# Graph GRU on one core: the state's turn between layers moves from DMA transposes to 32x32 block turns on VectorE carried through DRAM, with a skewed order of layers and inputs laid out beforehand

**Trace summary.** The page is one execution under the profiler, slowest core; times in us unless marked ns, Lnnn a source line. Parts: engine busy times, 40 slices in busy tenths (PEclk is TensorE's granted clock), DMA queues, the critical chain, the costliest instruction groups (busy, mean ns, idle before and its releaser), DMA issues.

```text
span 248.4 us, 4703 instructions
## 1 busy us (share of the span) xinstructions
PE 232.6 (94%) x1370; PEld 121.2 (49%) x1370; DVE 178.7 (72%) x380; ACT 183.0 (74%) x316; POOL 160.7 (65%) x185
## 2 busy tenths in 40 slices
PE   7759889999999999999999999999999999999971
PEld 4334345454455554545555545454555554545530
DVE  0985758698877578798866777889677565665754
ACT  3274897888888587988888669899887686867640
POOL 4344787759875758588976586688867656464320
PEclk9986999999999999999999999999999999999997
DMA  7990013464665425545536342335236242423113
GB/s 195 291 282 4 4 37 67 98 141 118 138 127 127 114 59 130 120 125 128 131 107 148 84 95 53 63 63 105 43 75 135 65 106 46 81 45 63 24 55 114
DMA packets 74156, 24.87 MB, mean 100 GB/s; under 512 B 48746, under 2 KB 74096, under 8 KB 74144
## 3 DMA queue, kind: packets, MB, share of 16 engines
q1 hardware_dynamic: 73616, 24.33, 42.8%
q0 software_dynamic: 128, 0.20, 0.3%
q10 hardware_dynamic: 400, 0.20, 0.3%
HBM read 8.98 MB, written 4.19 MB: 53 GB/s over the span
## 4 chain that ended last, share of the span: by engine, by line
PE 86%; DVE 7%; ACT 3%; POOL 1%; issue 1%; DVEq 0%; ACTq 0%; POOLq 0%
PE ps_r L297 8%; PE ps_z L298 8%; PE ps_r L301 8%; PE ps_z L297 8%; PE ps_z L301 8%; PE ps_r L298 8%; PE ps_u L349 4%; PE ps_n L387 4%; PE ps_u L350 4%; PE ps_n L389 4%; PE ps_n L388 4%; PE ps_n L297 4%; PE ps_n L301 4%; PE ps_n L298 4%; PE ps_turn L397 3%; PE ps_turn L306 1%
## 5 line engine op out<-in xcount | busy, mean ns | idle before, releaser
L732 POOL TENSOR_TENSOR kept<-z_sb,state 128x512 f32<-128x512 f32 x48 | 61.0, 1271 | 50.6 <-ACT z_sb L473 44.9
L636 DVE SCALAR_TENSOR_TENSOR ps_n<-z_sb,ps_n 128x512 f32<-128x512 f32 x48 | 33.4, 695 | 48.3 <-ACT ps_n L486 48.1
L486 ACT ACTIVATE ps_n<-ps_n,biases,back_scale 128x512 f32<-128x512 f32 x48 | 36.0, 750 | 38.8 <-PE ps_n L389 38.8
L479 ACT ACTIVATE r_sb<-ps_r,gate_bias,back_scale 128x512 f32<-128x512 f32 x48 | 37.1, 772 | 4.7 <-PE ps_r L301 4.7
L473 ACT ACTIVATE z_sb<-ps_z,gate_bias,back_scale 128x512 f32<-128x512 f32 x48 | 37.1, 773 | 0.0
L737 POOL TENSOR_TENSOR state<-state 128x512 f16<-128x512 f32 x32 | 37.0, 1156 | 0.0
L629 DVE SCALAR_TENSOR_TENSOR ps_n<-ps_n,bhn_scaled,r_sb 128x512 f32<-128x512 f32 x48 | 35.9, 749 | 0.0
L622 DVE SCALAR_TENSOR_TENSOR u<-ps_u,u 128x512 f16<-128x512 f32 x48 | 32.8, 684 | 2.9 <-ACT u L491 1.4
L644 DVE SCALAR_TENSOR_TENSOR state<-ps_n,kept 128x512 f32<-128x512 f32 x48 | 33.2, 691 | 1.6
L457 ACT ACTIVATE normed<-x_all,shift,inv_std 128x128 f32 (+1 forms) x64 | 27.3, 493 | 4.4 <-POOL shift L719 4.4
L349 PE MATMUL ps_u<-adj_one,nodes 128*128 (+1 forms) x192 | 27.1, 222 | 2.6 <-POOL nodes L723 2.0
(11 more groups left out here) (103 smaller groups left out, 484.1 us busy)
## 6 DMA issues: line engine op xcount, KB each, us to landing
x_all<-in_x SPq DMA_DIRECT2D x16, 256.0 KB, 3.9
adj_int<-in_adj SPq DMA_DIRECT2D x16, 256.0 KB, 4.2
out_h<-x_all SPq DMA_DIRECT2D x16, 256.0 KB, 2.3
nodes<-state SPq DMA_TRANSPOSE x64, 2.4
state<-nodes SPq DMA_TRANSPOSE x24, 2.5
wih_rows<-in_L_gnn_w_ih ACTq DMA_DIRECT2D x1, 192.0 KB, 3.8
wl_rows<-in_L_gnn_weight SPq DMA_DIRECT2D x1, 192.0 KB, 3.4
whh_rows<-in_L_gnn_w_hh POOLq DMA_DIRECT2D x1, 192.0 KB, 5.3
```

The source lines that it names most:

```text
L479: act.activation(r_sb[:, :], ps_r[it.parity][:, :], ACT.Sigmoid, bias=gate_bias[:, R:R + 1], scale=back_scale[:, R:R + 1]).then_inc(s_r, 1)
L486: act.activation(bank[:, :], bank[:, :], ACT.Tanh, bias=biases[:, NN:NN + 1], scale=back_scale[:, NN:NN + 1]).then_inc(s_tanh, 1)
L636: dve.scalar_tensor_tensor(out=ps_n[it.parity][:, :], in0=z_sb[:, it.parity, :], scalar=1.0, in1=ps_n[it.parity][:, :], op0=ALU.subtract, ...
L732: pool.tensor_tensor(kept[:, it.parity, :], z_sb[:, it.parity, :], state[:, source(it), it.j, :], ALU.mult).then_inc(s_kept, 1)
```

**Old kernel.**

| | before |
|---|---|
| device time, median of 3 | 249.69 us (249.66 to 251.05) |
| the profiled execution: time / span | 250.35 us / 248.4 us |
| TensorE (PE) busy | 232.6 us (94%) |
| VectorE (DVE) busy | 178.7 us (72%) |
| ScalarE (ACT) busy | 183.0 us (74%) |
| GpSimd (POOL) busy | 160.7 us (65%) |
| DMA queue that carries loads, turns and stores | 24.33 MB in 73,616 packets, 42.8% of 16 engines' span |

**Computes.**

```python
A = (adj != 0).astype(x.dtype)                 # 64 graphs of 128 nodes, 128 features
h = maximum(layernorm(x), 0)
x0 = x
for i in range(3):
    m = einsum('bnd,de->bne', h, weight[i])
    aggr = einsum('bst,bsd->btd', A, m)
    gi = aggr @ w_ih.T + b_ih;  gh = h @ w_hh.T + b_hh
    r = sigmoid(gi_r + gh_r);  z = sigmoid(gi_z + gh_z)
    n = tanh(gi_n + r * gh_n)
    h = (1 - z) * n + z * h
out = x0 + h
```

**Patch.** The order of the items is now skewed: in the steady part layer 1 of group g is followed by layer 2 of group g-2 and layer 3 of group g-4, in one unrolled sequence instead of a loop over batches. The high and low halves are interleaved as one 4-byte word each, and VectorE turns a state's words in 32x32 blocks. One DMA writes the blocks to DRAM and four read them back, placed so that the blocks together are turned as well; 37 states go that way. The first five inputs and six states at either end of the order are turned by TensorE instead. The inputs come laid out for the kernel (x both ways, the weights already turned), the output leaves feature by node and is turned outside the kernel, and x is added by GpSimd (scaled in one operation, added in another) before the last combination. So the turn after layer 3 is gone.

```diff
...
+GROUPS = 16
+SLOTS = 4
+X_SLOTS = 8
+ONE_SLOTS = 8
+NORM_SLOTS = 2
 LAG = 3
...
+ORDER = ([(1, 0), (1, 1), (1, 2), (1, 3), (2, 0), (2, 1), (1, 4), (2, 2), (3, 0), (1, 5), (2, 3), (3, 1)]
+         + [i for g in range(6, GROUPS) for i in ((1, g), (2, g - 2), (3, g - 4))]
+         + [(2, GROUPS - 2), (2, GROUPS - 1)] + [(3, g) for g in range(GROUPS - 4, GROUPS)])
+ITEMS = len(ORDER)
...
+TURNED = ((1, 0), (1, 1), (2, 0), (1, GROUPS - 1), (2, GROUPS - 2), (2, GROUPS - 1))
+URGENT = ((1, 2), (2, GROUPS - 3))
...
+LOAD_X_TURNED = {g: 3 + g if g < SLOTS else X_SCALED[g - SLOTS] + 1 for g in range(GROUPS)}
...
+FLIP = {(0, g): m for g, m in FLIP0.items()} | {
+    i: AT[i] + (2 if i in URGENT else 3) for i in ORDER if i[0] < LAYERS and i not in TURNED}
+BOUNCES = sorted(FLIP, key=lambda what: (FLIP[what], what in LATE, -what[0]))
+BOUNCE_NO = {what: k for k, what in enumerate(BOUNCES)}
+BACK = {what: m if what in URGENT else m + 1 for what, m in FLIP.items()}
...
+        def node_part_by_graph(layer, g, c):
+            return nodes[:, layer, g % SLOTS, :].bitcast(F16).rearrange("p (d g c) -> p c g d", g=GPG, c=2)[:, c]
+        def normed_graph(g, b):
+            return normed[:, g % NORM_SLOTS, :].rearrange("p (d g) -> p g d", g=GPG)[:, b, :]
...
+        def each(step):
+            for m in range(ITEMS + LAG):
+                step(m, [ORDER[m - i] if 0 <= m - i < ITEMS else None for i in range(LAG + 1)])
...
-            def flip(dst, src, done):
-                sp.dma_start_transpose(dst.rearrange("p (b n) -> p b n", n=P), src).then_inc(done, 16)
-            def parts0(group, j):
-                sp.wait_ge(s_nodes0, group + 1)
-                for c in (0, 1):
-                    flip(state16[:, 0, j, c, :], nodes16[:, 0, j, c, :], s_parts0[c][j])
-            def nodes(it):
-                sp.wait_ge(s_hi[it.layer - 1], it.group + 1)
-                flip(nodes16[:, 1, it.j, 0, :], state16[:, 1, it.j, 0, :], s_nodes[0][it.j])
-                sp.wait_ge(s_lo[it.layer - 1], it.group + 1)
-                flip(nodes16[:, 1, it.j, 1, :], state16[:, 1, it.j, 1, :], s_nodes[1][it.j])
...
+            def write_flipped(what):
+                k = BOUNCE_NO[what]
+                sp.wait_ge(s_flip, k + 1)
+                sp.dma_start(bounce[k], flipped[:, k % SLOTS, :]).then_inc(s_landed[k % SLOTS], 16)
+            def read_back(what):
+                k = BOUNCE_NO[what]
+                layer, g = what
+                sp.wait_ge(s_landed[k % SLOTS], (k // SLOTS + 1) * 16)
+                if layer == 0:
+                    wait_before(sp, s_kept, done(1, g - SLOTS))
+                    dst = words[:, 0, g % SLOTS, :]
+                else:
+                    wait_before(sp, s_agg, done(layer + 1, g - SLOTS))
+                    dst = nodes[:, layer, g % SLOTS, :]
+                for j in range(GPG):
+                    sp.dma_start(dst[j * Q:(j + 1) * Q, :].rearrange("s (i x) -> s i x", i=GPG),
+                                 bounce[k].rearrange("(i s) (j x) -> j s i x", i=GPG, j=GPG)[j]
+                                 ).then_inc(landed(what)[0], 16)
...
+            def step(m, back):
+                for what in at_step(FLIP, m):
+                    write_flipped(what)
+                for what in at_step(BACK, m):
+                    if what not in URGENT:
+                        read_back(what)
+                if back[2] is not None and back[2][0] == LAYERS:
+                    store(back[2][1])
+                for g in at_step(LOAD_X, m):
+                    load_x(g)
+                for g in at_step(LOAD_ADJ, m):
+                    load_adj(g)
+                for g in at_step(LOAD_X_TURNED, m):
+                    load_x_turned(g)
+                for what in at_step(BACK, m):
+                    if what in URGENT:
+                        read_back(what)
+            for g in range(SLOTS):
...
             def aggregate(it):
-                if it.layer == 1:
-                    pe.wait_ge(s_nodes0, it.group + 1)
-                    pe.wait_ge(s_one, it.group + 1)
+                layer, g = it
+                n = AT[it]
+                if layer == 1:
+                    pe.wait_ge(s_nodes0, g + 1)
+                    pe.wait_ge(s_one, g + 1)
+                elif (layer - 1, g) in TURNED:
+                    pe.wait_ge(s_nlo, turns((layer - 1, g)))
                 else:
-                    for c in (0, 1):
-                        pe.wait_ge(s_nodes[c][it.j], (it.batch * (LAYERS - 1) + it.layer - 1) * 16)
-                wait_before(pe, s_ulo, it.n)
+                    pe.wait_ge(*landed((layer - 1, g)))
+                wait_before(pe, s_ulo, n)
                 for b in range(GPG):
                     cols = slice(b * P, (b + 1) * P)
-                    a = adj_one[:, bass.ds(it.group * N + b * P, P)]
-                    pe.matmul(ps_u[:, cols], nodes16[:, source(it), it.j, 0, cols], a, start=True, stop=False)
-                    m = pe.matmul(ps_u[:, cols], nodes16[:, source(it), it.j, 1, cols], a, start=False, stop=True)
+                    a = adj_one[:, g % ONE_SLOTS, cols]
+                    pe.matmul(ps_u[:, cols], node_part_by_graph(layer - 1, g, 0)[:, b, :], a, start=True, stop=False)
+                    m = pe.matmul(ps_u[:, cols], node_part_by_graph(layer - 1, g, 1)[:, b, :], a, start=False, stop=True)
                 m.then_inc(s_agg, 1)
 
-            def hidden_part_r(it, first_use):
-                hi, lo = (state16[:, source(it), it.j, c, :] for c in (0, 1))
-                if it.layer == 1:
-                    for c in (0, 1):
...
+            def hidden_part(it, gate, bank):
+                layer, g = it
+                if layer == 1:
+                    hi, lo, cols = part0(g, 0), part0(g, 1), columns0(bank[:, :])
                 else:
-                    pe.wait_ge(s_lo[it.layer - 2], it.group + 1)
-                wait_before(pe, s_r, it.n - 1)
-                product(ps_r[it.parity], R, WHH, hi, lo, True, False, first_use)
...
             def turn(it):
-                pe.wait_ge(s_state, it.n + 1)
-                wait_before(pe, s_taken, it.group)
+                layer, g = it
+                pe.wait_ge(s_state, AT[it] + 1)
+                wait_turn_free(pe, it)
                 for b in range(GPG):
                     cols = slice(b * P, (b + 1) * P)
-                    m = pe.transpose(ps_turn[:, cols], state[:, 1, it.j, cols], ident[:, :])
+                    m = pe.transpose(ps_turn[:, cols], state[:, layer, g % SLOTS, cols], ident[:, :])
                 m.then_inc(s_turn, 1)
 
...
             def new_state(it):
-                dve.wait_ge(s_fresh, it.n + 1)
-                dve.wait_ge(s_kept, it.n + 1)
-                dve.scalar_tensor_tensor(out=state[:, 1, it.j, :], in0=ps_n[it.parity][:, :], scalar=-H_SCALE,
-                                         in1=kept[:, it.parity, :], op0=ALU.mult, op1=ALU.add).then_inc(s_state, 1)
-            def result(it):
-                dve.wait_ge(s_turn, it.group + 1)
-                cols = group_columns(it.group)
-                dve.scalar_tensor_tensor(out=x_all[:, cols], in0=ps_turn[:, :], scalar=1.0 / H_SCALE,
-                                         in1=x_all[:, cols], op0=ALU.mult, op1=ALU.add).then_inc(s_taken, 1)
...
+            def nodes_lo(it):
+                layer, g = it
+                dve.wait_ge(s_nhi, turns(it))
+                dve.tensor_tensor(node_part_by_graph(layer, g, 1), by_graph(ps_turn[:, :]),
+                                  node_part_by_graph(layer, g, 0), ALU.subtract).then_inc(s_nlo, 1)
+            def flip(what):
+                layer, g = what
+                k = BOUNCE_NO[what]
+                if layer == 0:
+                    dve.wait_ge(s_nodes0, g + 1)
+                    src = nodes[:, 0, g % SLOTS, :].rearrange("p (i d g) -> p i g d", i=GPG, g=GPG)
+                    dst = flipped[:, k % SLOTS, :].rearrange("p (i g s) -> p i g s", i=GPG, g=GPG)
+                else:
+                    dve.wait_ge(s_lo, splits(what))
+                    src = words[:, layer, g % SLOTS, :].rearrange("p (g j s) -> p j g s", g=GPG, j=GPG)
+                    dst = flipped[:, k % SLOTS, :].rearrange("p (j d g) -> p j g d", j=GPG, g=GPG)
+                wait_before(dve, s_landed[k % SLOTS], k // SLOTS * 16)
+                dve.transpose(dst, src).then_inc(s_flip, 1)
...
+            def scaled_x(g):
+                pool.wait_ge(s_xt[g % SLOTS], (g // SLOTS + 1) * 16)
+                wait_before(pool, s_kept, done(LAYERS, g - 2))
+                pool.tensor_scalar(x_scaled[:, g % 2, :], x_turned[:, g % SLOTS, :], H_SCALE, None, ALU.mult).then_inc(s_xs, 1)
...
             def kept_part(it):
-                if it.layer == 1:
-                    pool.wait_ge(s_state0, it.group + 1)
-                pool.wait_ge(s_z, it.n + 1)
-                wait_before(pool, s_state, it.n - 1)
```

(282 more changed lines are left out.)

506 lines of the change are left out of this document (240 added, 266 removed).

**Outcome.** The changed kernel takes 287.23 us (286.10 to 290.23) against 249.97 us, a ratio of 1.15 (95% interval 1.1398 to 1.1603): 37.3 us slower. Its profiled execution took 286.10 us, with a span of 284.2 us.

The account below looks back on a forecast made before the run. The prediction took TensorE, busy throughout the steady part, to bound the kernel. From 249.7 us it took 9 us of gains and added 2 us of waits, for 242.7 us, range 235 to 254.

Parts of the forecast that it names:

- TensorE's own turns: Turns of six states and one more first input come in on TensorE: 7 x 0.44 = 3.1 us.
- GpSimd's load: Per group, two more 128x512 operations, near 2.3 us; GpSimd then needs 12.0 of 13.0 us.
- 2 us of waits in all: Allowance for TensorE waits, with VectorE and GpSimd over 90% busy in fixed order.
- VectorE's block turns: Per group, three block turns for one result addition less: near 1.4 us more at 0.69 us each.
- The strided operands: Aggregation matmuls lose 0.05 us each, 19 us, time about 260 us; slower by over 1% had chance 0.18.
- The gains: Net turns about 4 us, end of kernel 1.3 us, first item 3 to 4 us: together about 9 us.
- The turns that went: Turns behind layer 3 leave TensorE: 16 x 0.44 = 7.0 us.
- head start: Before the first item, transposes and copies ahead of the scales go: gain of 3 to 4 us.
- The trip through DRAM: States going through DRAM have some two items' time, so the transfers should hide.

Follow-up runs that it names:

- packed words: Node words of the six states TensorE turns laid 4 instead of 16 bytes apart, against the changed kernel: 261.99 us, 1.0461 of before.
- contiguous halves: All halves in two contiguous planes, a graph's nodes side by side, states not turned properly, against the changed kernel: 256.98 us, 1.026 of before.

**Why the prediction was wrong.**

The prediction was 242.7 us, in a range of 235 to 254; the kernel took 287.23 us instead of 249.97. An item below is one layer of one group of four graphs, 48 in all, counted in the order in which they are worked.

**The main cause is the copies behind TensorE's own turns.** Six states, three at each end of the order, are turned by TensorE instead of going through DRAM. The prediction counted them as 0.44 us of TensorE each and left out the two copies that bring a turned state back into memory. The copies write 2-byte halves 16 bytes apart and take 2.45 us each, one after the other, while the next item has nothing to work on: TensorE waited 18.5 us in six waits for them. With those words laid side by side, and nothing else changed, the copies took 0.75 us and the kernel 261.99 instead of 287.23 us: 25.2 of the 37.3 us. In the profiled executions TensorE was then idle for 15.7 us less and, with the same matmuls, busy for 9.1 us less. The shorter busy time goes with the granted clock, which falls from 1.00 to about 0.7 (matmuls 0.43 instead of 0.23 us apart, the 1.2 GHz level) in stretches behind these waits, and stays at 1.00 among the last five items with packed words. No run measured the clock's part by itself, and some of it lies ahead of the first slow copy. The Trainium skill, "SBUF — State Buffer", in the section "Door 1: The DMA port swizzle", says that memory works in 16-byte lines and that each access that goes to a new line costs extra. The trace agrees with that, 2.45 us at 16-byte steps against 0.75 us at 4-byte steps. The same section of the Trainium skill would still have steps of up to eight bf16 elements, which are 2 bytes each, be free. That is just the step of the slow copies, and there the measurement decides.

**GpSimd's load was foreseen and priced too low.** The prediction took two more operations of 1.155 us, 12.0 us of work per group of 13.0, and 2 us of waits in all. The two operations take 1.50 and 1.28 us, and its subtractions into interleaved halves go from 1.156 to 1.285 us, so it needs about 13 us per group (93.98 of 104.28 us between 93.72 and 198.00 us, where a group takes 14.4 us). As it works in a fixed order, the new state waits for its product, and TensorE's next matmuls for that state. With the addition of x left out the kernel took 279.44 us, 7.8 us less, and with x left out beside packed words 254.31 us, 7.7 us less than with packed words alone.

**VectorE's block turns cost more than assumed and nothing in the end.** They take 1.12 us and not 0.69. With x left out TensorE was busy throughout the middle, with VectorE at 112.60 of 130.00 us.

**The strided operands were named as the risk, with the wrong size and place.** The prediction gave the aggregation 0.05 us more per matmul, 19 us in all. Aggregation matmuls came 0.062 instead of 0.056 us apart, and the nine on the old state, which it didn't price, 0.226 instead of 0.216: 0.14 us per item, 6.7 us over 48. With contiguous halves and without x the kernel took 248.65 us, 5.7 us less than with packed words and without x; 4.1 us of it fell in the 30 items of the middle, where TensorE was busy throughout in both. With x the same edit saved 2.3 us there, as GpSimd's pace hid the rest.

**The gains were real in their place and mostly did not reach the end.** These three costs sum to 25.2 + 7.7 + 5.7 = 38.6 us, so what is left of the change is a gain of about 1.3 us and not 9, in a kernel that leaves out the addition of x altogether. The turns that went do show: 30 items of the middle take 129.95 us without the three costs, against 134.3 before, which is ten turns of 0.44 us. The first item started 4.65 us earlier, a little more than forecast. But item 12 started at 83.17 us even without the three costs, against 77.78 before: the head start was gone by then. The first twelve items took 8 to 10 us longer (67.7 us with contiguous halves, 69.7 us with x left out as well, 59.7 us before), as much as the addition of x cost, and the prediction had no term for it. With packed words alone TensorE was idle for 11.2 us in these items, against 2.7 us before. Of that, 5.7 us are three waits for GpSimd's node halves of the next groups, and 1.8 us one wait for a state on its way back from DRAM. The second group's shift for the layer norm, which the kernel before had ready at 13.21 us, ahead of its first item, came at 15.63 us, behind the first item. No run separated the waits of this first dozen, so what each of them costs stays open. The trip through DRAM was otherwise hidden as forecast: that wait, 1.4 us long in the changed kernel, is the only one.

**What to carry to other kernels.**

When a path is replaced only in the steady part, price the substitute at the ends by all of its steps, up to the write that the next item waits for: there nothing runs beside it. A layout chosen to suit a DMA is paid by every engine that touches it, so look for its smallest step on each write, and give the few tiles that don't take the DMA a layout of their own. A head start at the first item counts only if what feeds the second and third comes earlier too.

**What the runs showed of the hardware.**

- A copy of 128x512 values out of a turned bank to 2-byte halves took 0.60 us on ScalarE when contiguous, 0.75 us at 4-byte steps and 2.46 us at 16-byte steps (from memory 0.64 us contiguous and 0.79 us at 4-byte steps). VectorE's subtraction out of the same bank took 0.69, 0.74 and 2.44 us.
- A turn of 128x512 4-byte words in 32x32 blocks took 1.10 to 1.12 us on VectorE, whether its source or its target lay at 16-byte steps; an ordinary 128x512 operation there took 0.69 us.
- TensorE's granted clock was 0.72, 0.72 and 0.69 in stretches of 5.5 to 6 us behind waits for two copies of 2.45 us each, with 512-column matmuls 0.43 us apart, and 1.00 over the same items where the copies took 0.75 us.
- Loading 128x128 float16 weights took TensorE 147 ns at 16-byte steps and 98 ns contiguous. Aggregation matmuls came 0.062 us apart with the former and 0.056 us with the latter, and also 0.056 us with packed words at 4-byte steps (eight from 228.51 to 228.96 us).
- GpSimd's multiplication of 128x512 float32 values by a constant took 1.50 us, longer than its sum of two such tensors, 1.28 us.
